# A graph network layer: ScalarE fetches the rows of one column of 22 groups of edges instead of 10

### What is the reference?

```python
h = relu(layernorm(x))
# layer(h, edge_index, edge_attr, ...)
row, col = src, dst
e = concat([h[row], edge_attr], axis=1) @ w1.T + b1
e = elu(batchnorm(e, bn1_w, bn1_b))            # statistics over all edges
s = segment_sum(e, col, num_segments=n)
cnt = segment_sum(ones, col, num_segments=n)
agg = s / maximum(cnt, 1.0)[:, None]
o = concat([h, agg], axis=1) @ w2.T + b2
x = x + elu(batchnorm(o, bn2_w, bn2_b))
```

### What was edited?

A constant says over how many steps the 128 rows of one group are spread. It goes from 32 to 16, so `ACT_ROWS`, the rows whose numbers are loaded at once (every second step), goes from 8 to 16, and four single-row transfers instead of two stand behind each of the two evictions of a step. The first step with such transfers is the 8th instead of the 10th. By the formula of `BY_ACT`, (384 - 8) // 16 - 1 = 22 groups get column 2 in this way; before, (384 - 10) // 32 - 1 = 10. GpSimd skips that column's gather for each of them.

```diff
-    ACT_STEPS = 32
+    ACT_STEPS = 16
     ACT_ROWS = 2 * P // ACT_STEPS
-    ACT_FIRST = 10
+    ACT_FIRST = 8
     ACT_K = K - 2
     BY_ACT = [next(n for n in range(ACT_FIRST + (f + 1) * ACT_STEPS + 6, GROUPS) if n not in PICKED and n not in BY_ROWS)
               for f in range((LOOPED - ACT_FIRST) // ACT_STEPS - 1)]
```

### What does the profiler show before the change?

The page is one execution under the profiler, slowest core; times in us unless marked ns, Lnnn a source line. Parts: engine busy times, 40 slices in busy tenths (PEclk is TensorE's granted clock), DMA queues, the critical chain, the costliest instruction groups (busy, mean ns, idle before and its releaser), DMA issues.

```text
span 2329.8 us, 54378 instructions
## 1 busy us (share of the span) xinstructions
PE 2077.4 (89%) x13765; PEld 1500.3 (64%) x13765; DVE 1961.4 (84%) x3807; ACT 849.4 (36%) x1301; POOL 1609.6 (69%) x1663
## 2 busy tenths in 40 slices
PE   6689999989889899998999898999886799999996
PEld 5456666666666566666666666666664688888873
DVE  6489898889988898898999888989875688888886
ACT  5322322323223333333333333322222455555554
POOL 5777777777777777777777777777777455555543
PEclk9799999999999999999999999999997899999997
DMA  7545555555555555555555555555554777777741
GB/s 203 171 157 185 180 176 172 180 173 189 172 180 168 180 185 170 179 181 167 190 175 180 170 180 179 173 181 181 168 174 145 247 249 249 248 245 249 240 152 56
DMA packets 180192, 431.03 MB, mean 185 GB/s; under 512 B 38859, under 2 KB 68171, under 8 KB 179960
## 3 DMA queue, kind: packets, MB, share of 16 engines
q1 hardware_dynamic: 132088, 335.39, 42.0%
q0 software_dynamic: 45024, 92.20, 14.1%
q10 hardware_dynamic: 2848, 0.92, 0.2%
HBM read 318.71 MB, written 109.66 MB: 184 GB/s over the span
## 4 chain that ended last, share of the span: by engine, by line
POOL 56%; issue 20%; PE 16%; DVEq 2%; DMA 2%; DVE 2%; ACT 1%; ACTq 0%; POOLq 0%; SPq 0%
POOL edge_buf L684 54%; PE ps L906 6%; PE ps L917 5%; DMA edge_buf<-p_table,src_idx 2%; DVEq L1344 2%; PE ps L927 1%; POOL edge_buf L719 1%; PE ps L981 1%; PE ps L869 1%; PE ps L870 1%; DVE agg L1348 0%; PE ps L982 0%; PE ps L857 0%; PE ps L837 0%; DVE one_hot L1269 0%
## 5 line engine op out<-in xcount | busy, mean ns | idle before, releaser
L684 POOL DMA_INDIRECT edge_buf<-p_table,src_idx x1407 | 1338.8, 952 | 439.1 <-issue 423.4
L1048 ACT ACTIVATE edge_buf<-ps,vecs 128x512 f32<-128x512 f32 x391 | 269.1, 688 | 1164.8 <-PE ps L857 1113.4
L1237 DVE TENSOR_SCALAR node_hot_a<-ps,node_id 128x512 fp32r<-128x512 f32 x607 | 425.5, 744 | 14.6 <-PE ps L870 11.3
L1237 DVE TENSOR_SCALAR node_hot_c<-ps,node_id 128x512 fp32r<-128x512 f32 x606 | 424.8, 744 | 14.9 <-PE ps L870 14.6
L857 PEld LDWEIGHTS ps<-ident,edge_buf 128*128 128x128 f32 x1417 | 171.3, 144 | 383.3 <-DMA edge_buf<-p_table,src_idx 277.2
L837 PE MATMUL ps<-edge_buf,wT 128*128 128x512 f32 x716 | 406.0, 650 | 0.0
L719 POOL TENSOR_SCALAR edge_buf<-edge_buf,bn_k 128x1024 f32<-128x1024 f32 x196 | 234.0, 1195 | 211.2 <-PE ps L906 195.7
L1227 DVE BATCH_NORM_STATS2 stats<-edge_buf 128x6 f32<-128x512 f32 x384 | 263.4, 686 | 126.9 <-ACT edge_buf L1048 121.4
L857 PE MATMUL ps<-ident,edge_buf 128*128 128x128 f32 x1417 | 228.0, 284 | 147.4 <-DMA edge_buf<-p_table,src_idx 146.6
L1237 DVE TENSOR_SCALAR node_hot_b<-ps,node_id 128x512 fp32r<-128x512 f32 x404 | 287.9, 744 | 17.0 <-PE ps L870 16.1
L1105 ACT ACTIVATE edge_buf<-ps,minus_one 128x1024 f32<-128x1024 f32 x196 | 218.1, 1113 | 196.6 <-PE ps L906 196.6
(11 more groups left out here) (118 smaller groups left out, 2376.9 us busy)
## 6 DMA issues: line engine op xcount, KB each, us to landing
edge_buf<-in_edge_attr SPq DMA_DIRECT2D x130, 768.0 KB
z_edges<-edge_buf SPq DMA_DIRECT2D x130, 768.0 KB
edge_buf<-z_edges SPq DMA_DIRECT2D x130, 768.0 KB, 4.3
win_rows<-p_table SPq DMA_DIRECT2D x1920, 0.5 KB
edge_buf<-p_table,src_idx POOLq DMA_INDIRECT x1407
edge_buf<-p_table ACTq DMA_DIRECT2D x1280, 0.5 KB
w_all<-in_src SPq DMA_DIRECT2D x33, 256.0 KB
p_table<-x_sb SPq DMA_DIRECT2D x7, 448.0 KB, 2.8
```

The lines of the kernel that those rows point to most:

```text
L684: pool.indirect_dma_start(out=g_buf[0:rows, r % U, k * C:(k + 1) * C], out_offset=None, in_=p_dram[:, :], in_offset=bass.IndirectOffsetOnA ...
L1048: act.activation(z_buf[:, n % EB, 0:edges], bank[:, 0:edges], ACT.Identity, bias=vecs[:, 5:6]).then_inc(saved, 1)
L1237: dve.tensor_scalar(node_hot[order % RING], src_bank[j % 2], node_id[:, a:a + 1], None, ALU.is_equal).then_inc(node_hot_ready, 1)
```

### How long did it take before?

| | |
|---|---|
| median of 3 runs | 2336.09 us |
| the profiled execution's own time, and its span | 2331.66 us, 2329.8 us |
| busy: PE, DVE, POOL, ACT | 2077.4 us (89%), 1961.4 us (84%), 1609.6 us (69%), 849.4 us (36%) |
| ACT's single-row transfers | 1280 of 0.5 KB |
| SP's single-row transfers | 1920 of 0.5 KB |
| POOL's gathers | 1407 |
| mean DMA rate | 184 GB/s |

### What was expected?

GpSimd's gathers were taken to bound the gather stage, with later stages unchanged. From 2336.1 us, minus 15.2 for twelve gathers, plus 1 for picked-group waits, gave 2321.9 us; predicted 2322 us, range 2314 to 2338.

### Faster or slower?

The kernel now needs 1.4% more time.

The changed kernel takes 2366.65 us (median of 4 runs, 2364.67 to 2371.1); the kernel before, run beside it, 2334.4 us. The ratio is 1.0145, 95% interval 1.013 to 1.0159: slower by 32 us by the two medians (34 us by the ratio). The profiled execution has a span of 2363.7 us, and ScalarE issues 2816 transfers of one row instead of 1280.

What follows compares the result with a forecast made beforehand.

Steps and rivals of the forecast that it cites:

- The bound and the relief: Gather stage: GpSimd's gathers set the pace, so twelve fewer at 1.26 us each save 15.2 us.
- ScalarE's step: Gather stage: with four transfers a step costs ScalarE 3.0 us, 3.5 with row-number loads, against 4.5 us available; it fits.
- The wait at a picked group: TensorE's 1.66 us wait for the late eviction grows about 1.3 us, some 20 times, 26 us on TensorE.
- TensorE's waits for gathered rows hold most of that: Gather stage: TensorE's existing waits for rows absorb most of the 26 us, leaving 1 us at the end.
- The path named for a slower time: Gather stage: TensorE falls a buffer ring behind, GpSimd waits the whole 26 us, 2347 us; slower by over 0.3% given 0.10.

### Why was the prediction wrong?

The change was forecast to save 14 us (2322 us, range 2314 to 2338) and cost 32 us: 2366.65 us against 2334.4 us beside it.

**The main cause.** Sixteen single-row transfers in two steps make ScalarE late with the eviction of each picked group (those groups whose rows TensorE picks by one-hot products; there are 33 of them). TensorE cannot start the products of the next picked group before this eviction has emptied their bank. It then stood still for 5.2 us on average (166.1 us in 32 waits, 33.5 us before), and while it stood its granted clock fell from 1.00 to 0.50, from 2.4 to 1.2 GHz; the products behind the wait came every 0.43 us instead of every 0.23. The first product behind the wait took 0.79 or 0.80 us behind 30 of the 32 waits, and 0.50 us behind all 32 in the kernel before. That fallen clock is the loss. With 20 extra products (4.6 us) in place of each stand the mean clock between 400 and 1600 us was 1.00 instead of 0.94, the eviction was just as late (148 us of these products and 27.4 us of waiting), and the kernel took 2317.78 us, 48 us less. These 48 us are the 32 us of the measured loss and the 16 us of relief that the changed kernel could not use.

The Trainium skill describes this in "TensorE: Matmul & The Clock Gate", section "HAM oscillation — how this bites in real kernels": a long enough gap in TensorE's work sends the gate back to half rate, and the work behind the gap runs throttled. The trace agrees, with a granted clock of 0.50 behind a stand of 5.23 us.

**The bound and the relief: right.** The prediction took GpSimd's gathers as the bound and 12 x 1.26 = 15.2 us as their worth. With the twelve gathers left out and nothing put in their place the kernel before took 2319.63 us instead of 2335.44, 15.8 us less. In the changed kernel this relief came to nothing, since GpSimd was no longer the bound: with the gathers of twelve of the 22 groups put back and all transfers kept it took 2367.76 us, as against 2366.65.

**ScalarE's step: too small.** It was put at 3.0 to 3.5 us against 4.5 us to be had. Four transfers took 1.41 us, not 1.25, and the idle time behind an eviction rose from 0.18 us to 0.96 or 1.05. The three gaps without a load make about 1.65 us each from eviction to eviction, the one with a load of sixteen numbers about 3.2 us (2.55 us idle behind an eviction of 0.60): 8.1 us in two steps, 4.1 us a step, and more where the load was slow (median 1.24 us for sixteen numbers, longest 2.68 us). And TensorE's own pace in a step without a wait is 4.26 to 4.27 us; the mean of 4.5 us holds its waits for rows as well. So there was hardly any room, and at a picked group, where TensorE's own step is the shortest (some 1.7 to 3.2 us from eviction to eviction in the kernel before, against 3.3 us at the least for ScalarE with eight transfers), there was none.

**The wait at a picked group: mis-sized threefold.** It was forecast to grow by 1.3 us, some 20 times, 26 us in all; it grew by 4.1 us (1.05 to 5.2 us), 32 times, 133 us in all. The order of ScalarE's program is what makes it: between the eviction ahead of the picked group and its own stand eight transfers, another eviction and, every second time, the load. With just those eight transfers (and the load among them) moved behind the picked group's eviction, and nothing else changed, the kernel took 2321.3 us, within 1 us of the forecast. With a single row number loaded for a group instead of all of them the wait was 60.0 us and the time 2318.72 us.

**"TensorE's waits for gathered rows hold most of that", so that only 1 us reaches the end: right of the waits, and this is the step that failed.** The standing still was taken out of slack (idle time that costs nothing) even at five times the forecast size: the waits for gathered rows shrank by 124.6 us while those for the eviction grew by 132.6, and with the stands filled by products, as long as before, the kernel lost nothing to them. What the step left out is that 32 long stands are not the same as the short ones they replace, since the clock falls in the long ones. The time this costs, 48 us, had no term in the sum, which put 1 us on the end for the whole step.

**The path named for a slower time** was that TensorE falls a ring of buffers behind and GpSimd waits for it, 2347 us. That is the way the loss reached the end (GpSimd's wait for freed buffers went from 4.0 to 32.8 us between 400 and 1600 us), but it was priced with the stands alone, missed the clock, and came out 20 us too low.

**Not the cause: the transfers as traffic, or the lateness of their rows.** TensorE's waits for rows from DMA fell to 22.0 us, and with the same 2816 transfers in another order the kernel is faster than before. The Trainium skill, in "DMA: Bandwidth & Descriptors", section "Issuing engines are not separate DMA queues", says that spreading transfers over engines saves only the time that the sequencer takes to start them. Here the trace agrees: what was moved was such time, 1.26 us a gather from GpSimd, which had none to spare, to ScalarE, which takes 1.41 us for four of the 128 rows.

### What carries over to other kernels?

When work goes to an engine with "64% idle", price it where that engine's result is waited for, in the step with the shortest time between two results, and not by its mean. Put issues and register loads behind the eviction that another engine waits for. And look at how slack is cut up: here waits of TensorE of at most 2.0 us were free, and nearly the same total in pieces of 5 us was paid for with the clock behind them.

### What did the runs show of the hardware?

- A wait that fits in the slack can still cost: at 32 waits of 5.2 us on average, 30 of them followed by products at half clock (0.43 instead of 0.23 us apart), 48 us went, and useless work in the waits brought them back. Waits of at most 2.0 us at the same place, before the change, did not: the first product behind them took 0.50 us every time, against 0.80 us at half clock.
- Transfers of one row with the address in a register are issued beside the running eviction, but four of them take 1.41 us with an address of their own each, and 1.23 us when all use the same one.
- Loading row numbers into registers on ScalarE took 0.47 us for one number, 0.74 us for eight and 1.24 us for sixteen (medians of 22, 160 and 176 loads).
- A product of 128 columns in f32 with its weights loaded anew took 0.23 us at full clock (40 in 9.1 us; the trace shows each as two matmuls), as much as the pitch of the products of 512 columns behind it.
